# Residual of an attention layer added by VectorE, and its rows scaled by ScalarE

**Profiler page.** How to read it: one execution, slowest core, us unless ns; L and a number is a source line. 1 busy time by engine, 2 the same in 40 slices (tenths; PEclk the granted TensorE clock), 3 DMA queues, 4 the chain that set the end, 5 groups by cost and what they waited for, 6 DMA issues and landing times.

```text
span 312.8 us, 9098 instructions
## 1 busy us (share of the span) xinstructions
PE 279.2 (89%) x2702; PEld 249.7 (80%) x2702; DVE 201.7 (64%) x770; ACT 192.4 (61%) x518; POOL 177.8 (57%) x204
## 2 busy tenths in 40 slices
PE   5999999999989898959999959999999999999700
PEld 3787878777868777747999949999999999999700
DVE  1596659576858797574766654444444588888871
ACT  3488595957757666852466524556666655777842
POOL 2500121775757676766577777777555547666640
PEclk9999999999999999996999997999999999999955
DMA  5990100120201010331111233333312634554140
GB/s 150 337 290 10 35 3 36 35 71 28 71 26 37 26 38 29 87 98 61 37 46 44 80 108 102 95 96 112 89 53 54 208 100 145 165 173 135 60 168 34
DMA packets 23556, 27.93 MB, mean 89 GB/s; under 512 B 4250, under 2 KB 16584, under 8 KB 23510
## 3 DMA queue, kind: packets, MB, share of 16 engines
q1 hardware_dynamic: 19190, 18.82, 20.7%
q0 software_dynamic: 4320, 8.53, 8.1%
HBM read 16.17 MB, written 11.62 MB: 89 GB/s over the span
## 4 chain that ended last, share of the span: by engine, by line
PE 29%; DVE 9%; issue 6%; DVEq 3%; SPq 3%; DMA 2%; POOL 1%; ACT 1%; POOLq 0%; ACTq 0%
PE pair L724 13%; PE bank L741 6%; PE pair L741 5%; DVEq L1213 3%; DVE z L1245 2%; DVE z L1239 2%; DVE w_t L1219 2%; PE pair L716 2%; SPq L306 1%; DVE st L1251 1%; SPq L307 1%; PE bank L631 1%; DVE y_sb L1228 1%; DVE xtT L1207 1%; DMA yb<-expert_rows 1%
## 5 line engine op out<-in xcount | busy, mean ns | idle before, releaser
L876 ACT ACTIVATE h<-pair,w_t 128x128 f32<-128x128 f32 x284 | 81.2, 369 | 55.8 <-PE pair L724 54.2
L416 POOL DMA_INDIRECT expert_rows<-y_sb,xt x71 | 72.1, 1016 | 39.8 <-DVE y_sb L1228 27.6
L393 POOL DMA_INDIRECT routed_rows<-x,slot_of x64 | 71.2, 1112 | 37.9 <-issue 31.4
L724 PE MATMUL pair<-xtT,w_t 128*128 128x128 f32 x568 | 77.5, 280 | 0.9 <-DVE w_t L1219 0.8
L724 PEld LDWEIGHTS pair<-xtT,w_t 128*128 128x128 f32 x568 | 70.6, 195 | 2.1 <-DVE w_t L1219 1.7
L1219 DVE COPY w_t<-w_sb 128x516 f32 x71 | 31.8, 448 | 24.4 <-issue 23.7
L741 PE MATMUL pair<-w_sb,h 128*128 x288 | 38.2, 276 | 0.4 <-ACT h L876 0.4
L741 PE MATMUL bank<-w_sb,h 128*128 x280 | 38.0, 280 | 0.0
L791 ACT ACTIVATE expo<-pair 128x1024 f32<-128x1024 f32 x32 | 33.0, 1030 | 5.0 <-PE pair L510 2.9
L741 PEld LDWEIGHTS pair<-w_sb,h 128*128 128x128 f32 x288 | 35.0, 192 | 0.8 <-issue 0.8
L741 PEld LDWEIGHTS bank<-w_sb,h 128*128 128x128 f32 x280 | 34.9, 196 | 0.1
(11 more groups left out here) (206 smaller groups left out, 499.9 us busy)
## 6 DMA issues: line engine op xcount, KB each, us to landing
xt<-routed_rows SPq DMA_DIRECT2D x71, 66.0 KB, 1.9
yb<-expert_rows SPq DMA_DIRECT2D x7, 512.0 KB, 3.6
x_tok<-in_L_attn_x_dram SPq DMA_DIRECT2D x8, 256.0 KB, 3.0
w_sb<-in_L_ffn_W_dram SPq DMA_DIRECT2D x1, 2048.0 KB, 9.4
out_dram<-z SPq DMA_DIRECT2D x7, 256.0 KB, 2.1
expert_rows<-y_sb,xt POOLq DMA_INDIRECT x71
routed_rows<-x,slot_of POOLq DMA_INDIRECT x64
routed_rows<-pad_rows SPq DMA_DIRECT2D x8, 66.0 KB
```

What stands on the lines that cost most here:

```text
L393: pool.indirect_dma_start(out=xs_dram, out_offset=bass.IndirectOffsetOnAxis(ap=slot_of[:, s, t, k:k + 1], axis=0), in_=x2[:, s * T + t, :] ...
L416: pool.indirect_dma_start(out=y_dram, out_offset=bass.IndirectOffsetOnAxis(ap=xt_u[:, i % XR, D:D + 1], axis=0), in_=y_sb[:, i % YR, :], i ...
L724: mm = nc.tensor.matmul(B[i % 2][:, cols(c)], w1_t[:, i % WR, cols(c)], xtT[:, i % 2, :], start=True, stop=True)
L876: ins = nc.scalar.activation(h[:, i % 2, cols(c)], B[i % 2][:, cols(c)], ACT.Gelu, bias=w1_t[:, i % WR, F + c:F + c + 1])
```

**Starting point.**

| what | value |
|---|---|
| time, median of 3 | 314.5 us (314.47 to 314.88) |
| the profiled execution's own time | 314.68 us |
| its span | 312.8 us |
| mean granted TensorE clock | 0.959 |
| busy share of the span | PE 89%, DVE 64%, ACT 61%, GpSimd 57% |

**Computes.**

```python
def layer(x):                                   # x: (8, 512, 128) float32
    q, k, v = heads(x @ w_qkv)                  # 16 heads of 8
    qf, kf = elu1(q @ proj), elu1(k @ proj)     # elu1(a) = a + 1 if a > 0 else exp(a)
    attn = (qf @ (kf.T @ v)) / (qf @ kf.sum(0) + 1e-8)
    x = layernorm(x + attn @ w_out + b_out)     # eps 1e-5
    score = l2norm(x @ Wp.T) @ l2norm(sim).T / temperature
    top_v, top_i = top_k(score, 2)
    p = softmax(top_v)
    y = sum(p[j] * (gelu(x @ W1[top_i[j]] + b1) @ W2[top_i[j]] + b2) for j in (0, 1))
    return layernorm(x + y)
```

**Change tried.**

- The residual is no longer added by the four centring products per sequence. `row_statistics` adds `x_tok` to the bank on VectorE into `sum1_x` in SBUF and takes the statistics from there; the bank is free after that addition. `x_tok` gets four buffers, held until the sum is done.
- The rows now have a mean to take off: `shift_sums` (VectorE) computes minus mean times root, and `norm_rows` moves from VectorE (one instruction for four row groups) to ScalarE (four activations with scale and bias), one iteration later in ScalarE's order.
- GpSimd takes the root of the layer norm between the second and third of the four second-choice scatters, and expert scatters are reordered at the start of the tiles.
- The rank uses two products instead of five; VectorE computes running sums of `member` with two more additions.
- The padding rows are written one per slot from slot 12, instead of eight in slot 13.
- On several engines the order within an iteration and in the first slots is changed. The table load for Gelu moves into the tail, and the first tile's transposition waits until the last features have left the PSUM pair.

```diff
...
@@ -58,14 +59,14 @@
         return min(2 * N // P * (max(s, EARLY - 1) + 1) + E - 1, NT - 1)
 
 
-    PE_TAIL = {0: "sums7", 1: "gate6_den7", 2: "num7", 3: "mix7", 5: "rank6", 6: "x2T7", 8: "gate7", 11: "rank7"}
-    ACT_TAIL = {0: "sums7", 1: "gate6_num7", 4: "tanh6", 6: "x2T7", 8: "squares7", 12: "tanh7"}
-    DVE_TAIL = {1: "invert7", 2: "guard6", 3: "attn7_top6", 4: "stats7", 5: "rows7", 6: "place6", 8: "weigh6", 9: "guard7",
-                10: "top7", 12: "place7", 13: "list_a", 14: "weigh7", 15: "list_b", 16: "list_c", 18: "list_d"}
-
-    PADS_AT = 13
-
-    Y_EARLY = 10
+    PE_TAIL = {0: "sums7", 1: "gate6_num7", 2: "expand7", 3: "mix7", 4: "rank6", 7: "x2T7", 9: "gate7", 12: "rank7"}
+    ACT_TAIL = {0: "sums7_gate6", 1: "num7", 5: "tanh6", 6: "rows7", 8: "x2T7", 9: "squares7", 13: "tanh7"}
+    DVE_TAIL = {1: "guard6_invert7", 2: "attn7", 3: "top6_stats7", 6: "shift7", 7: "place6", 9: "weigh6", 10: "guard7",
+                11: "top7", 12: "place7", 14: "list_a", 15: "weigh7", 16: "list_b", 17: "list_c", 18: "list_d"}
+
+    PADS_AT = 12
+
+    Y_EARLY = 8
 
     C_AT = {0: 47, 1: 51, 2: 55, 3: 59, 4: 63, 5: 67, 6: 71}
     C_AGGR, C_SHIFT, C_ROWS, C_STORE = 6, 9, 10, 13
...
@@ -122,7 +122,7 @@
-        x_tok = sb("x_tok", [P, 2, T, D])
+        x_tok = sb("x_tok", [P, XQ, T, D])
...
@@ -151,7 +153,7 @@
-        member = sb("member", [P, T + 1, E], BF16)
+        member = sb("member", [P, 2 * T + 3, E], BF16)
...
@@ -281,8 +284,8 @@
         @block.sync
         def _(sp):
             def load_x(s):
-                wait_if(sp, s_xT, s - 1)
-                sp.dma_start(x_tok[:, s % 2, :, :], x_view[s]).then_inc(s_x_in[s % 2], 16)
+                wait_if(sp, s_sum, s - XQ + 1)
+                sp.dma_start(x_tok[:, s % XQ, :, :], x_view[s]).then_inc(s_x_in[s % XQ], 16)
 
             def load_tile(i):
                 wait_listed(sp, i)
@@ -300,11 +303,11 @@
                 row = sp.value_load(tab[j:j + 1, 2:3], min_val=0, max_val=E * CAP - P)
                 sp.dma_start(xt[:, i % XR, :], xs_dram[bass.ds(row, P), :]).then_inc(s_xt[i % XR], 16)
 
-            def write_pads():
-                sp.wait_ge(s_pad_row, 1)
-                for e in range(E):
-                    row = sp.value_load(pad_row[0:1, e:e + 1], min_val=0, max_val=E * CAP - P)
-                    sp.dma_start(xs_dram[bass.ds(row, P), :], pad_rows[:, :]).then_inc(s_pads, 16)
+            def write_pad(e):
+                if e == 0:
+                    sp.wait_ge(s_pad_row, 1)
+                row = sp.value_load(pad_row[0:1, e:e + 1], min_val=0, max_val=E * CAP - P)
+                sp.dma_start(xs_dram[bass.ds(row, P), :], pad_rows[:, :]).then_inc(s_pads, 16)
 
             def load_y(s):
                 for r in range(YR):
@@ -349,8 +352,8 @@
             for i in range(LOOK):
                 load_tile(i)
             for i in range(NT + 14):
-                if i == PADS_AT:
-                    write_pads()
+                if 0 <= i - PADS_AT < E:
+                    write_pad(i - PADS_AT)
                 if i + LOOK < NT:
                     load_tile(i + LOOK)
                 for s in range(SEQS - 1):
@@ -371,6 +374,7 @@
         def _(pool):
             def root_ln1(s):
                 pool.wait_ge(s_ln1, 3 * s + 3)
+                wait_if(pool, s_x2, s)
                 nc.gpsimd.tensor_tensor(rs1[:, :], ve1[:, :], minus_half[:, :], ALU.pow).then_inc(s_rs1, 1)
 
             def root_norm(s):
@@ -443,13 +447,12 @@
                                     in_=spread[:, :, :].rearrange("p t (h i) -> p t h i", i=HD),
                                     compare_op=ALU.not_equal, fill=1.0, base=0,
                                     pattern=[[-G, T], [-1, HEADS], [0, HD]], channel_multiplier=1).then_inc(s_ones, 1)
-            nc.gpsimd.tensor_scalar(center[:, :], ident[:, :], 1.0, -1.0 / D, ALU.mult, ALU.add).then_inc(s_ones, 1)
 
             nc.gpsimd.memset(x2[:, :, D + 1:XW], 0.0).then_inc(s_dest, 1)
             nc.gpsimd.iota(x2_i[:, :, D], [[2 * N, SEQS], [2, T]], base=0, channel_multiplier=2 * T)\
                 .then_inc(s_dest, 1)
             nc.gpsimd.memset(tri[:, :], 1.0).then_inc(s_dest, 1)
-            nc.gpsimd.memset(member[:, T, :], 0.0).then_inc(s_dest, 1)
+            nc.gpsimd.memset(member[:, :, :], 0.0).then_inc(s_dest, 1)
             nc.gpsimd.iota(part_i[:, :], [[1, 1]], base=0, channel_multiplier=1).then_inc(s_dest, 1)
             nc.gpsimd.memset(seg_e[:, SEQS, :], 0.0).then_inc(s_dest, 1)
             nc.gpsimd.memset(seg_one[:, :], 1.0).then_inc(s_dest, 1)
@@ -475,21 +478,25 @@
                 if q >= 0:
                     root_norm(q)
                 if o >= 0:
-                    second_choice(o, range(T))
+                    second_choice(o, range(0, 2))
                 if r >= 0:
                     root_ln1(r)
+                if o >= 0:
+                    second_choice(o, range(2, T))
             first_choice(SEQS - 3, range(T))
             root_norm(SEQS - 2)
             second_choice(SEQS - 3, range(T))
+            scatter_y(0)
             root_ln1(SEQS - 1)
-            for i in range(3):
+            for i in range(1, 4):
                 scatter_y(i)
             first_choice(SEQS - 2, range(T))
             root_norm(SEQS - 1)
+            scatter_y(4)
             second_choice(SEQS - 2, range(T))
-            scatter_y(3)
+            scatter_y(5)
             first_choice(SEQS - 1, range(T))
-            for i in range(4, 10):
+            for i in range(6, 8):
                 scatter_y(i)
             second_choice(SEQS - 1, range(T))
             for i in range(NT + 14):
@@ -510,10 +517,10 @@
-                pe.wait_ge(s_x_in[s % 2], 16 * (s // 2) + 16)
+                pe.wait_ge(s_x_in[s % XQ], 16 * (s // XQ) + 16)
-                    mm = nc.tensor.transpose(B[4][:, cols(t)], x_tok[:, s % 2, t, :], ident[:, :])
+                    mm = nc.tensor.transpose(B[4][:, cols(t)], x_tok[:, s % XQ, t, :], ident[:, :])
@@ -566,7 +573,7 @@
             def numerators(s):
                 pe.wait_ge(s_feat, 4 * s + 4)
                 pe.wait_ge(s_kv_w, s + 1)
-                wait_if(pe, s_x2, s)
+                wait_if(pe, s_sum, s)
                 for c in range(FC):
                     mm = nc.tensor.matmul(B[6][c * G:(c + 1) * G, :], kv_w[:, c * G:(c + 1) * G], q_feat[:, c, :],
                                           start=True, stop=True)
@@ -593,14 +600,12 @@
                     mm = nc.tensor.matmul(B[7][:, cols(t)], spread[:, t, :], inv_den[:, :], start=True, stop=True)
                 mm.then_inc(s_spread, 1)
 
-            def mix_x(s):
+            def lay_bias(s):
                 pe.wait_ge(s_num_sb, s + 1)
                 if s == 0:
                     pe.wait_ge(s_bo3, 1)
-                    pe.wait_ge(s_ones, 6)
+                    pe.wait_ge(s_ones, 4)
                 nc.tensor.matmul(B[6], ones_b[0:3, :], bo3[:, :, :].rearrange("k t d -> k (t d)"), start=True, stop=False)
-                for t in range(T):
-                    nc.tensor.matmul(B[6][:, cols(t)], xT[:, s % 2, cols(t)], center[:, :], start=False, stop=False)
 
             def mix_heads(s):
                 pe.wait_ge(s_attnT, s + 1)
@@ -633,16 +638,14 @@
                 mm.then_inc(s_gate, 1)
 
             def rank(s):
-                pe.wait_ge(s_member, s + 1)
+                pe.wait_ge(s_member, 3 * s + 3)
                 pe.wait_ge(s_dest, 14)
                 W = (T + 1) * E
-                nc.tensor.matmul(rank_bank(s)[:, 0:W], tri[:, :], member[:, :, :].rearrange("p t e -> p (t e)"),
+                nc.tensor.matmul(rank_bank(s)[:, 0:W], tri[:, :], member[:, 1:T + 2, :].rearrange("p t e -> p (t e)"),
                                  start=True, stop=False)
-                for t in range(T):
-                    mm = nc.tensor.matmul(rank_bank(s)[:, (t + 1) * E:W], ones_b[:, :],
-                                          member[:, t:t + 1, :].broadcast_to([P, T - t, E]),
-                                          start=False, stop=(t == T - 1))
-                mm.then_inc(s_rank, 1)
+                nc.tensor.matmul(rank_bank(s)[:, 0:W], ones_b[:, :],
+                                 member[:, T + 2:2 * T + 3, :].rearrange("p t e -> p (t e)"),
+                                 start=False, stop=True).then_inc(s_rank, 1)
 
             def keep_warm(n, bank):
                 for _ in range(n):
@@ -681,11 +684,11 @@
                 queries(0, 1, j)
             pe.wait_ge(s_cols, 1)
             nc.tensor.matmul(B[7][:, 0:E], wp_raw[:, :], simT[:, :], start=True, stop=True).then_inc(s_gfold, 1)
+            values(1)
             sums(0)
 
             for s in range(1, SEQS):
                 r, q = s - 1, s - 2
-                values(s)
                 for j in range(2):
                     keys(s, 0, j)
                 transpose_sums(r)
@@ -700,18 +703,22 @@
                 for j in range(2):
                     queries(s, 0, j)
```

(94 more changed lines are left out.)

**Outcome.** New time over old: 1.059, so slower.

The changed kernel takes 333.6 us (329.9 to 334.4) against 314.5 us: 1.059 times the time before, with a 95% interval of 1.051 to 1.067. The profiled execution took 334.4 us, with a span of 332.7 us. It is slower by 19.1 us, where 11.5 us less was forecast. Of all runs told here one is left out as slow, a fourth one of the kernel with 13 filler products (333.5 us, 1.7% above the fastest of that kernel).

The account below looks back on a forecast made before the run. The prediction took TensorE to bound the attention loop, idled mainly by one round trip. Its terms, 5 + 3 - 2 + 5.5 = 11.5 us less, gave 303 us, range 297 to 311.

Parts of the forecast that it names:

- the centring products taken off TensorE: Attention loop: removing 40 records of 288 ns frees 1.15 us of TensorE a sequence, up to 8 us; 5 us counted.
- the round trip through GpSimd's root: Attention loop: TensorE's transposes waited 6.3 us for rows scaled after GpSimd's scatters and root; breaking this counted as 3 us.
- the paddings: Sync queue, 175.5 to 184.5 us: one padding per slot sends the next load about 8 us sooner; 5.5 us gained.
- ScalarE's added scalings: Attention loop: four more scalings a sequence, 494 ns each, on ScalarE, about 11 of 15 us busy; 2 us lost.
- TensorE's work bound the loop: Attention loop: TensorE's records fill 14 to 15 us of every 15 us up to 130 us.
- the way to a slower kernel: ScalarE's chain closes a longer round trip, a microsecond a sequence, and padded slots starve tiles: 319 us; slower 0.10.
- tiles starved by the padded slots: Tiles after the loop: second half of the slower case, together with ScalarE's longer round trip 319 us; slower 0.10.

**Why the prediction was wrong.**

The forecast was 11.5 us less: 5 us for the centring products taken off TensorE, 3 us for the round trip through GpSimd's root, 5.5 us for the paddings, and 2 us lost to ScalarE's added scalings. Measured were 19.1 us more.

The main cause of the 19.1 us is where VectorE's new shift instruction stands. It takes 0.15 us, but it was put behind two feature passes of 2.35 us, and everything else waits for it in a closed round: ScalarE scales the rows with it (1.65 us for four), TensorE transposes the rows in program order ahead of all its later products of the iteration, and the next statistics, root and shift follow from those. With that one instruction moved ahead of the two passes, and the rest of the change as it is, the kernel took 316.2 us: 17.4 of the 19.1 us came back.

About half of what came back is the wait itself and about half is what the wait does to TensorE's clock. TensorE stood idle 3.4 us an iteration, and the products behind it ran at the lower level, 0.43 us apart instead of 0.23. When that wait was filled with 27 products whose results are thrown away, the granted clock in the loop was 1.00 instead of 0.92, an iteration took 18.7 us instead of 20.3, and the kernel 325.1 us instead of 333.6. With 13 products 1.9 us of the wait stayed idle and 330.9 us were measured; there two iterations in which the clock stayed at 1.00 took 18.7 us, and those in which it fell 20.3 us. The Trainium skill's page "TensorE: Matmul & The Clock Gate", in Part 1, says that an idle TensorE goes down to half of its clock; the trace agrees (0.43 us to 0.23 us).

The moved shift does not make the change worth its while. The 316.2 us contain what the spread paddings give. The kernel before with only the paddings spread took 309.7 us, so that the rest of the change still costs 6.6 us with the shift moved. In the profiled executions, of 314.6 and 310.1 us, 3.3 us of the difference lie in the loop (117.7 us against 114.4) and 1.5 us behind it.

Point by point:

- The prediction let TensorE's work bound the loop. In the trace before, a steady iteration took 17.3 us and TensorE was busy for 16.2 of them, and GpSimd's own round fits the same 17.3 us: its roots began at 103.8 and 121.1 us, and between them it had one long pause, 2.5 us, in which VectorE scaled and placed rows. So a round of waits set the pace there too; this is read from the trace and was not tried by itself.

```profile
103.77 1.06 POOL L374 TENSOR_TENSOR rs<-ve,minus_half 128x4 f32<-128x4 f32 x1
107.31 1.19 POOL L393 DMA_INDIRECT routed_rows<-x,slot_of  x1 [2.47 <-issue]
...
121.10 1.05 POOL L374 TENSOR_TENSOR rs<-ve,minus_half 128x4 f32<-128x4 f32 x1
```

- It counted 5 us for the centring products taken off TensorE. They are gone, but the loop is no shorter for it: with the shift moved, the time from the first to the last of eight copies of `kv_w` (ScalarE makes one for each sequence) was 117.7 us against 114.4 before. With the heads also normalized ahead of the pick of experts, a steady iteration took 17.2 to 17.3 us as before, and TensorE was busy for 15.4 of them instead of 16.2. With another engine's round setting the pace, freed TensorE time turned into idle time.
- It counted 3 us for breaking the round trip through GpSimd's root. That round did open: behind the first sequence's, GpSimd now waits 27.7 us over six times for VectorE's variances, against 7.6 us over two before. But the change closed a longer one, and TensorE's wait for the rows went from 6.3 us over five sequences to 22.9 us over seven.
- It counted 2 us lost for ScalarE's added scalings. Their duration was right (484 ns mean, 1.65 us for four) and their load does little: with the rows scaled on VectorE again the kernel took 317.8 us, no better than with ScalarE scaling and the shift early. The step that failed is here: the sum priced the move to ScalarE by its load and put the wait of the new round at nothing, though its text names what stands ahead of the scaling (a feature pass, the shift). The wait, with the lower clock behind it, cost 17.4 us.
- It counted 5.5 us for the paddings. That term held: spread in the kernel before, with nothing else changed, they give 4.7 us (309.7 against 314.3), with TensorE's idle time and the lower clock behind it both gone.
- It did name this round as the way to a slower kernel, at a microsecond a sequence, 319 us in all and a chance of 0.10. The mechanism was right and its size was not: 2.9 us in a steady iteration (17.3 to 20.3), of which 1.6 us is the clock. It counted one feature pass ahead of the shift (1.2 us) where two stand (2.35 us), and no lower clock behind the wait. The tiles starved by the padded slots, the other half of that case, did not come: the paddings gained.

What holds the 3.3 us that the loop still loses with the shift moved stays open. There, heads wait behind a pick of experts and that behind GpSimd's root (3.2 us of TensorE's idle time); with the heads put first, 315.2 us, the pick itself stands in front of the sum. Neither these orders nor the scaling on ScalarE has been cleared, and the 1.5 us behind the loop were not looked into.

**What to carry to other kernels.**

In a pipelined loop over engines that run in program order, follow each new instruction's result to who waits for it, and look at what stands ahead of it in its own queue: a tiny instruction behind a long one can set the pace. Write the round down as a sum of durations before counting work taken off the busiest engine, for that work is worth something only if it lies in the round. Add what an idle TensorE loses at the lower clock afterwards; here that was about as much as the wait itself. And when a change has several parts, measure the good part alone: a repaired change has to beat the kernel with that part, not the kernel before.

**What the runs showed of the hardware.**

Filling a wait with 27 useless products, about 3 us in six iterations, made the kernel 8.5 us faster (325.1 against 333.6 us), since the granted clock no longer fell. Filling less than half of the same wait (13 products, 1.6 us) gave 2.7 us: in five of six iterations 1.9 us stayed idle, behind which the clock held once (the iteration took 18.7 us) and fell four times (20.3 us where the loop goes on). GpSimd's root of 128x4 values took 1.39 to 1.45 us in six of the changed kernel's eight, the first of them at 35.6 us, before any scatter, and 1.01 to 1.06 us in the kernel before; why is not shown.
